# Second layer's qkv bias as two rows of the projection's weight tile

## The diff under test

`qkv_b` is loaded as row 64 of the staging tile of the `c` weights and is centred and split with them. Its low part then lands in row 64 of the low tile, its high part is copied by ACT from row 64 of the staging tile into row 96 of the same low tile. The input's operand for that tile is a new array `xc`: rows 0 to 63 are the high `c` part of `x`, copied by ACT for each image, rows 64 to 127 are 1.0, set once. DVE's two additions become copies.

```diff
-    "load_bqk": [23.52],
...
-    "centre": [-84.806, -58.068, 4.752, 5.814, 10.02, 14.001],
+    "centre": [-84.806, -58.068, 4.752, 5.814],
...
+BIAS_AT, BIAS_HIGH_AT = 64, 96
+BIASES = 9
...
-        bqk = sb("bqk", [ROWS, QK_W])
-        bv = sb("bv", [ROWS, V_W])
...
+        xc = sb("xc", [128, COLS], F32R)
...
-            rows = slice(0, 64 if i else 128)
+            rows = slice(0, BIAS_AT + 1 if i else 128)
             eng.wait_ge(s_w2hi, 2 * n + half + 1)
...
                 sp.dma_start(st[rows, 0:g], qkv_w[a:b, :]).then_inc(s_stage2[i], 16)
+                if i:
+                    sp.dma_start(st[BIAS_AT:BIAS_AT + 1, 0:g], row(qkv_b)).then_inc(s_stage2[i], 16)
...
-                sp.dma_start(bqk[:, :], row(qkv_b[0:QK_W]).to_broadcast([ROWS, QK_W])).then_inc(s_bias, 16)
...
-                sp.dma_start(bv[:, :], row(qkv_b[QK_W:QK_W + V_W]).to_broadcast([ROWS, V_W])).then_inc(s_bias, 16)
...
-                return [(xh[n][:, 0, :], lo_a), (xl[n][:, :], hi_a), (xh[n][:, 1, :], lo_c),
+                c_high = xc[:, :] if n else xh[n][:, 1, :]
+                return [(xh[n][:, 0, :], lo_a), (xl[n][:, :], hi_a), (c_high, lo_c),
                         (xh[n][:, 1, :], hi_c), (xh[n][:, 0, :], hi_a)]
...
-                            pe.wait_ge(s_w2lo, W2_LOWS)
+                            pe.wait_ge(s_w2lo, 2)
+                            pe.wait_ge(s_w2lo_c, 2)
+                            pe.wait_ge(s_w2bias, 2)
+                            pe.wait_ge(s_ident, N_ZEROED)
...
                 nc.scalar.activation(w2[2 * i][rows, cols], stage2[i][rows, cols], ACT.Copy).then_inc(s_w2hi, 1)
+                if i:
+                    nc.scalar.activation(w2[3][BIAS_HIGH_AT:BIAS_HIGH_AT + 1, cols],
+                                         stage2[i][BIAS_AT:BIAS_AT + 1, cols], ACT.Copy).then_inc(s_w2bias, 1)
...
+                if n:
+                    nc.scalar.activation(xc[0:64, :], q_bank((img, name, 0))[0:64, COLS:2 * COLS], ACT.Copy)
...
             def w2_twice():
                 dve.wait_ge(s_w2hi, 2)
+                dve.wait_ge(s_w2lo_c, 2)
...
-                nc.vector.tensor_tensor(qk2[:, r, cols], q_bank(use)[0:ROWS, :], bqk[:, cols],
-                                        ALU.add).then_inc(s_qk2, 1)
+                nc.vector.tensor_copy(qk2[:, r, cols], q_bank(use)[0:ROWS, :]).then_inc(s_qk2, 1)
...
-                nc.vector.tensor_tensor(v2[img % 2][:, r, cols], q_bank(use)[0:ROWS, 0:VCHUNK], bv[:, cols],
-                                        ALU.add).then_inc(s_v2, 1)
+                nc.vector.tensor_copy(v2[img % 2][:, r, cols], q_bank(use)[0:ROWS, 0:VCHUNK]).then_inc(s_v2, 1)
...
+            zeros += [late[BIAS_AT:BIAS_AT + 1, QK_W + V_W:W2_W]]
...
+            nc.gpsimd.memset(xc[64:128, :].bitcast(F32), 1.0).then_inc(s_ident, 1)
```

More of the change, by code:

```diff
@@ L871 @@
 W2_ORDER = [1, 0]
-W2_LOWS = 4
+BIAS_AT, BIAS_HIGH_AT = 64, 96
+BIASES = 9
 W2_HALF = [slice(0, W2_W // 2), slice(W2_W // 2, W2_W)]
@@ L1105, in vit_kernel @@
         s_w2lo = sem("s_w2lo")
+        s_w2lo_c = sem("s_w2lo_c")
+        s_w2bias = sem("s_w2bias")
+        s_aff = sem("s_aff")
         s_wtok_t = sem("s_wtok_t")
@@ L1166, in wtok_pair, with w2_low @@
             return wtok[0:2 * TOK_K, 2 * n:2 * n + 2, :].rearrange("k w e -> k (w e)")
-        def w2_low(eng, n, half):
+        def w2_low(eng, n, half, done):
             i, cols = W2_ORDER[n], W2_HALF[half]
-            rows = slice(0, 64 if i else 128)
+            rows = slice(0, BIAS_AT + 1 if i else 128)
             eng.wait_ge(s_w2hi, 2 * n + half + 1)
             eng.tensor_tensor(w2[2 * i + 1][rows, cols], stage2[i][rows, cols], w2[2 * i][rows, cols].bitcast(F32),
-                              ALU.subtract).then_inc(s_w2lo, 1)
+                              ALU.subtract).then_inc(done, 1)
         def q_bank(use):
@@ L1205, in vit_kernel @@
         x_rows = x.rearrange("n c (i r) w -> n c r i w", r=PATCH)
-        N_ZEROED = 3 + 3 + 4 + 2
+        N_ZEROED = 3 + 3 + 4 + 2 + 2
         N_ZEROED_EARLY = 3 + 3
@@ L1276, in load_w2_rows @@
                     load_w2(0, 0, 128)
-            def load_bqk():
-                sp.dma_start(bqk[:, :], row(qkv_b[0:QK_W]).to_broadcast([ROWS, QK_W])).then_inc(s_bias, 16)
             def load_biases():
-                sp.dma_start(bv[:, :], row(qkv_b[QK_W:QK_W + V_W]).to_broadcast([ROWS, V_W])).then_inc(s_bias, 16)
                 sp.dma_start(bproj[:, :], row(proj_b).to_broadcast([ROWS, DIM])).then_inc(s_bias, 16)
@@ L1318, in _ @@
                     load_w2_rows(i)
-                elif what == "load_bqk":
-                    load_bqk()
                 elif what == "load_biases":
@@ L1638, in turned @@
                 q_full(act, use)
+                if img == 0 and j == 0:
+                    act.wait_ge(s_aff, 1)
                 after(act, s_score, scored("f", img, 2 * (j - 2) + 1))
@@ L1803, in head_means @@
             def head_means(n):
[L1805 to L1812, removed]
+                if n == 2:
+                    dve.wait_ge(s_bias, BIASES * 16)
+                    nc.vector.tensor_scalar(aff[:, 0:2], aff[:, 0:2], float(FD) ** -0.5, None,
+                                            ALU.mult).then_inc(s_aff, 1)
+                    return
+                i = W2_ORDER[n]
+                dve.wait_ge(s_stage2[i], (4 + i) * 16)
+                src, rows = stage2[i], BIAS_AT + 1 if i else 128
                 step(nc.vector.reduce_sum(setup_mean[0:rows, n, :],
@@ L1862, in qk_bias @@
                 q_full(dve, use)
-                if img == 0:
-                    dve.wait_ge(s_centred2, 6)
                 if i == 0:
                     after(dve, s_ft, ev(img - 1, FH, FH - 1))
-                nc.vector.tensor_tensor(qk2[:, r, cols], q_bank(use)[0:ROWS, :], bqk[:, cols],
-                                        ALU.add).then_inc(s_qk2, 1)
+                nc.vector.tensor_copy(qk2[:, r, cols], q_bank(use)[0:ROWS, :]).then_inc(s_qk2, 1)
                 q_free(dve, use, s_qk2, ev(img, 6, i))
@@ L2079, in _ @@
                 else:
-                    w2_low(dve, 1, i)
+                    w2_low(dve, 1, i, s_w2lo)
         @block.gpsimd
@@ L2096, in _ @@
                 nc.gpsimd.memset(z, 0.0).then_inc(s_ident, 1)
+            pool.wait_ge(s_ident, N_ZEROED - 1)
+            nc.gpsimd.memset(xc[64:128, :].bitcast(F32), 1.0).then_inc(s_ident, 1)
             pool.wait_ge(s_ident, N_ZEROED)
@@ L2111, in centre @@
             def centre(n, half):
-                src, rows = (stage2[W2_ORDER[n]], 64 if W2_ORDER[n] else 128) if n < 2 else (bqk, ROWS)
+                src, rows = stage2[W2_ORDER[n]], BIAS_AT + 1 if W2_ORDER[n] else 128
                 pool.wait_ge(s_mean2, n + 1)
@@ L2121, in bias_h1 @@
                 pool.wait_ge(s_h1, ev(img, TILES, 1))
+                if img == 0:
+                    pool.wait_ge(s_bias, BIASES * 16)
                 after(pool, s_out[img % 2], img // 2 * TILES * 16)
@@ L2140, in _ @@
                 else:
-                    w2_low(pool, 0, i)
+                    w2_low(pool, 0, i, s_w2lo_c)
 _WEIGHTS = ["L0_tok_W", "L0_tok_b", "L0_tok_class_token", "L0_tok_pos_embed", "L0_attn_w_q", "L0_attn_w_k",
```

## The program it belongs to

```python
qkv = (x @ qkv_w + qkv_b).reshape(B, N, 3, H, HD)
q, k, v = (qkv[0], qkv[1], qkv[2])
q = _layernorm(q, q_norm_w, q_norm_b)
k = _layernorm(k, k_norm_w, k_norm_b)
attn = jax.nn.softmax(jnp.einsum('bhqd,bhkd->bhqk', q * scale, k), axis=-1)
...
gates = jax.nn.softmax(x @ wg_w, axis=-1)
```

## The kernel as it stood

| before | |
|---|---|
| time, median of 3 | 598.19 us (595.53 to 650.17) |
| profiled execution | 595.55 us |
| its span, slowest of 8 cores | 593.7 us |
| PE busy | 556.3 us (94%) |
| PE busy in 0 to 60 us / 60 to 120 us | 42.80 / 54.95 us |
| PE busy in 180 to 260, 260 to 340, 340 to 420, 420 to 500 us | 78.88, 78.62, 79.78, 80.00 us |
| granted clock in 0 to 60 / 60 to 120 / 180 to 500 us | 0.83 / 0.97 / 1.00 |
| ACT, DVE, POOL busy | 415.1, 380.7, 261.3 us |
| DMA share in 0 to 60 us | 0.87 |

### Profiler output for the unedited kernel

The page is one execution under the profiler, slowest core; times in us unless marked ns, Lnnn a source line. Parts: engine busy times, 40 slices in busy tenths (PEclk is TensorE's granted clock), DMA queues, the critical chain, the costliest instruction groups (busy, mean ns, idle before and its releaser), DMA issues.

```text
span 593.7 us, 12277 instructions; the slowest of 8 cores (592.1 to 593.7 us)
## 1 busy us (share of the span) xinstructions
PE 556.3 (94%) x3894; PEld 479.0 (81%) x3894; DVE 380.7 (64%) x1289; ACT 415.1 (70%) x1248; POOL 261.3 (44%) x240
## 2 busy tenths in 40 slices
PE   5876889999999999999999999999999999999686
PEld 5865778888899877987899778988898888977565
DVE  1735667866586657655785657676676668658741
ACT  3336846897678667797858867788768778885382
POOL 3006433733382427532562326433472348446341
PEclk9886899999999999999999999999999999999798
DMA  8799430040004000040003100030000000000000
GB/s 157 143 127 188 120 81 2 1 81 2 1 2 84 10 1 2 2 92 1 1 2 75 18 2 1 11 81 2 2 2 12 2 1 1 11 2 2 10 2 12
DMA packets 26721, 19.95 MB, mean 34 GB/s; under 512 B 10694, under 2 KB 26075, under 8 KB 26465
## 3 DMA queue, kind: packets, MB, share of 16 engines
q1 hardware_dynamic: 26657, 19.17, 16.3%
HBM read 17.75 MB, written 1.41 MB: 32 GB/s over the span
## 4 chain that ended last, share of the span: by engine, by line
PE 78%; ACT 6%; SPq 5%; DVE 4%; issue 3%; POOL 3%; DMA 1%; POOLq 0%; ACTq 0%; DVEq 0%
PE bank_q L1388 18%; PE bank_t L1527 9%; PE bank_q L1459 7%; PE bank_c L1542 7%; PE bank_s L1516 6%; PE bank_s L1505 6%; PE bank_c L1553 6%; PE bank_q L1366 5%; PE bank_q L1477 5%; PE bank_q L1395 5%; PE bank_q L1468 3%; ACT prob L1655 2%; ACT ximg L1692 1%; DMA late<-in_L_ffn_wg_w 1%; SPq L1244 1%
## 5 line engine op out<-in xcount | busy, mean ns | idle before, releaser
L2108 POOL TENSOR_TENSOR prob<-prob,rec 99x394 f32<-99x394 f32 x160 | 146.8, 922 | 214.6 <-DVE rec L2003 135.3
L1664 ACT ACTIVATE probt<-bank_t 99x396 f32<-99x396 f32 x160 | 77.5, 500 | 31.5 <-PE bank_t L1527 26.9
L1655 ACT ACTIVATE prob<-bank_s,negmax 99x197 f32<-99x197 f32 x192 | 79.5, 426 | 19.2 <-DVE negmax L1989 16.8
L2102 POOL TENSOR_TENSOR ss<-ss,eps_pow 99x12 f32<-99x12 f32 x32 | 73.8, 2313 | 43.2 <-DVE ss L1900 43.0
L1527 PEld LDWEIGHTS bank_t<-ident,prob 99*99 99x99 f32 x640 | 73.1, 168 | 15.5 <-issue 6.8
L1527 PE MATMUL bank_t<-ident,prob 99*99 99x99 f32 x640 | 81.9, 257 | 3.8 <-POOL prob L2108 3.8
L1989 DVE TENSOR_REDUCE negmax<-bank_s 99x2 f32<-99x394 f32 x96 | 51.7, 564 | 31.9 <-PE bank_s L1516 29.1
L1655 ACT ACTIVATE prob<-prob,negmax 99x197 f32<-99x197 f32 x128 | 57.4, 451 | 11.4 <-DVE negmax L1985 10.0
L1979 DVE CUSTOM_DVE_ANT_0 prob<-bank_s,dist 99x197 f32<-99x197 f32 x128 | 41.4, 360 | 22.6 <-PE bank_s L1505 10.8
L1642 ACT ACTIVATE late<-bank_q,aff 128x198 f32<-128x198 f32 x96 | 44.5, 521 | 14.8 <-PE bank_q L1468 14.2
L1542 PE MATMUL bank_c<-probt,values 99*96 99x198 f32 (+1 forms) x256 | 53.9, 335 | 0.7 <-ACT probt L1664 0.6
(11 more groups left out here) (143 smaller groups left out, 1265.3 us busy)
## 6 DMA issues: line engine op xcount, KB each, us to landing
ximg<-in_x SPq DMA_DIRECT2D x24, 196.0 KB, 4.1
ximg<-in_x SPq DMA_DIRECT2D x24, 189.0 KB, 4.9
qk<-in_L_ffn_qkv_w SPq DMA_DIRECT2D x1, 1152.0 KB, 12.1
dist<-dist_ext SPq DMA_DIRECT2D x7, 148.0 KB, 7.2
bqk<-in_L_ffn_qkv_b SPq DMA_DIRECT2D x1, 594.0 KB
out<-h1b SPq DMA_DIRECT2D x8, 74.2 KB
out<-h1b SPq DMA_DIRECT2D x8, 73.5 KB
dist<-in_L_tok_W SPq DMA_DIRECT2D x2, 288.0 KB, 3.9
```

Of the source, the lines that this page charges most:

```text
L1655: ins = nc.scalar.activation(prob[n % 4][:, r, 0:SEQ], a, ACT.Exp, bias=negmax[n % 4][:, r:r + 1], accum_out=psumr[n % 4][:, r:r + 1])
L1664: nc.scalar.activation(probt[n % PROBTS][:, :, :].rearrange("p a n -> p (a n)"), bank_t[n % BANKS_T][0:ROWS, 0:2 * COLS], ACT.Copy).then_i ...
L2102: nc.gpsimd.tensor_tensor(b, a, eps_pow[0:ROWS, 0:n], ALU.pow).then_inc(done, 1)
L2108: nc.gpsimd.tensor_tensor(pr, pr, rec[n % 4][:, :].unsqueeze(2).to_broadcast([ROWS, TILES, SEQ]), ALU.mult).then_inc(s_prob, 1)
```

## Expected

TensorE was taken to bound the kernel after the start (busy 317.3 of 320 us). Start 1.2 + 0.5 + 0.3 = 2.0 us plus images 0.8 us, on 596.9 us, gave 599.7 us; predicted 599.5 us, range 595.5 to 603.5 us.

## On the chip

Change in run time: +0.48%.

| | before | after |
|---|---|---|
| time, median of 20 | 596.35 us | 599.71 us |
| profiled execution: span, slowest of 8 cores | 593.7 us | 598.2 us |
| mean of the 8 cores' spans | 593.0 us | 595.8 us |
| PE busy / ACT busy / DVE busy / POOL busy | 556.3 / 415.1 / 380.7 / 261.3 us | 556.1 / 419.7 / 378.5 / 255.8 us |

The ratio of the times is 1.0048, 95% interval 1.0038 to 1.0059: the change costs 2.9 us (0.0048 x 596.35), with 2.3 to 3.5 us by the interval.

What follows compares the result with a forecast made beforehand.

Steps and rivals of the forecast that it cites:

- TensorE bounds the kernel, so DVE's relief buys nothing: After the start, matmuls unchanged; DVE's 99x384 addition takes 553 ns, a copy 555 ns, so no gain.
- The first copy paid in full, 1.2 us, the second in part, 0.5 us: At the start, ScalarE's two one-row copies, about 1.2 us each, delay the qkt copies: 1.2 + 0.5 us.
- the slack: At the start, exponentials behind the second one-row copy have a little room, so that copy costs only 0.5 us.
- One more DMA issue, 0.3 us: At the start, the added issue in the late group costs up to 0.81 us; 0.3 us was counted.
- 0.1 us an image for the input's copy, 0.8 us in all: In each image, a 0.33 us copy before the input's split; PE mostly has other work, so 0.1 us each.
- The clear slowdown to 611 us: Start slips 3.5 us, eight copies cost 2.7 us, lower TensorE clock 7 us; slower by over 2%: chance 0.05.

Runs made afterwards that it cites:

- both edits: The changed kernel with the two one-row copies moved later and the input's per-image copy done for the first image only: 599.34 us, ratio to before 1.0011.

## Looking back

### Why the prediction was right in its sum

The forecast was a loss of 2.8 us; it came to 2.9 us (ratio 1.0048, interval 1.0038 to 1.0059). The absolute time, 599.5 us in its last line and 599.7 us by its sum, against 599.71 us measured, is closer than the working deserves: the sum started from 596.9 us, where 20 executions of the kernel before gave 596.35 us. The main cause is what the forecast named first: two copies of a single row on ScalarE, 1167 ns each, put between the high parts of the weights and the copies that the first image's attention waits for. Moved some 30 us later in ScalarE's order, with all else kept, they left a ratio of 1.0012 (0.9998 to 1.0027); added alone to the kernel before, they gave 1.0020 (1.0005 to 1.0035). From the landing of the tile's load to the first scaling of probabilities they add 1.84 us on every core (11.4 to 13.25 us).

- **TensorE bounds the kernel, so DVE's relief buys nothing: right.** PE was busy for 556.3 us before and 556.1 us after, and a copy out of PSUM took as long as the addition, 553 ns for 99x384 and 688 ns for 99x512 (the forecast read only the former; the latter are 48 of the 80). The loads, the head means and the centring passes that went away show no gain up to the last image's statistics; from there to the end the mean over the cores is 0.4 us shorter, which is as much as it is in the kernel before with only the two row copies added (0.3 us), so it is no gain of the change either.
- **The first copy paid in full, 1.2 us, the second in part, 0.5 us: right in sum** (1.7 us forecast, 1.84 us measured), **but the slack was misplaced.** The forecast put it at the exponentials. In fact they moved by the whole 2.4 us of both copies (4.63 to 7.01 us behind the high part's start). The slack was at GpSimd: before, its own low parts held the first scaling up to 52.68 us, while ScalarE and DVE were ready some 0.5 us sooner (2.38 us of delay on ScalarE, 1.84 us at the scaling). The size of the slack was a guess. The chain of the kernel before named the engine that came last: GpSimd's 5.24 us of low parts, which begin at 47.47 us, right ahead of the scaling.
- **One more DMA issue, 0.3 us: about 0.25 us, less surely.** The forecast took the price from an issue of another tile (0.81 us at most). The added issue took 3.27 us, but in the kernel before, the issue that came then was as long (3.38 us), so these 3.27 us aren't the row's own price; why one issue there is so long isn't shown. The five issues into the tile kept the queue for 5.5 to 5.6 us, the four before for 5.3 us. From the first of them to the tile's head means it took 12.3 us in the mean of the four kernels that load the row and 12.0 us in the two that don't. When the head means begin scatters too widely between cores to show it (40.68 us in the mean after, 40.92 us before).
- **0.1 us an image for the input's copy, 0.8 us in all: right in sum, not in its spread.** With that copy of 0.33 us left out for all images but the first, the stretch from 73 us into the last image shrank by 0.7 us. Nothing of this arose before about 333 us, 0.2 us between there and 390 us, and 0.5 us between 400 and 450 us. One copy lies in each of these two stretches, so the other four of the six cost nothing that shows. The first image's copy, which was kept, moves PE by 0.2 us.
- **A term that the forecast lacked:** the same stretch is 0.8 us longer than before with those copies gone. The first image's copy makes 0.2 us of it. Some 0.3 us more arise by about 138 us and 0.2 us between 271 and 325 us; what makes them was not found.
- **How the parts add up:** 1.84 us of the row copies, 0.25 us of the issue and 1.5 us (0.7 and 0.8) up to the last image, less 0.4 us at the end, make 3.2 us, where the ratio has 2.9 us and the cores' mean spans differ by 2.7 us. The rest is in the scatter of the landings and of the clock, so the time can't tell the smaller terms apart.
- **The clear slowdown to 611 us did not come** (its own terms, 3.5, 2.7 and 7 us on 596.9 us, make 610 us)**:** the start slipped by some 2.1 us (1.84 and 0.25) and not 3.5, and the copies in the images were not paid in full. The granted clock of the slowest core was 0.83 over the first 60 us and 0.97 over the next 60, before and after.

### What to carry to other kernels

A copy's price on ScalarE went by its elements in a lane and not by its rows: 1159 elements took 1167 ns on one row, 1170 ns on 64 and 1172 ns on 65, and 198 elements on 64 rows took 328 ns. So before folding a small vector into a big tile, look at where its copy stands in the engine's order, and put it behind what others wait for. Here the two copies had 30 us to spare: PE asks for their rows only at the second layer's first projection. And when a step is put ahead of a meeting point of several engines, look for the engine that comes last there at present: the distance of the others to it is the slack, here some 0.5 us of 2.4. The input's copy cost nothing in four images, 0.2 us in one and 0.5 us in another: compare two traces at several places and not only at the ends.

### What the runs showed of the hardware

On one core of eight in each profile but that of the kernel before, the granted clock fell to half (1.2 GHz) for some us around 338 us, behind a wait of PE for ScalarE's late tile, of 1.42 us on core 1 of the kernel after. The other seven cores of that kernel wait 1.38 to 1.41 us there and keep their clock. Stretches of the kernel after, core 1, then core 0 (us, PE, PEld, DVE, ACT and POOL busy, granted clock, DMA share, GB/s):

```profile
336.00:342.00 6.00, 4.69 (x25) 4.10 (x26) 2.29 (x8) 3.10 (x7) 1.37 (x2) 0.72 0.02 4
```

```profile
336.00:342.00 6.00, 4.62 (x41) 3.61 (x39) 3.37 (x13) 4.64 (x15) 1.54 (x2) 1.00 0.01 4
```

In the same 6 us core 1 got 25 matmuls in and core 0 got 41. In the profile with both edits it was core 3, whose matmuls came some 1.5 us later from there to the last image. It fell on core 1, 5, 7, 3 and 7 in five profiles, whatever the kernel. A like drop stands between 65 and 74 us on cores 1, 2 and 3 of the kernel before (on core 3 the granted clock is 0.81 over these 9 us) and on none to three cores of the others; where it costs most, the stretch from the first scaling to the second pair of statistics takes 21.0 us and not 19.5. "TensorE: Matmul & The Clock Gate" of the Trainium skill, section "Part 1: The HAM clock gate (the "warmup" mystery)", has the clock halved behind idle time and given back by activity. The trace agrees in so far as the drop around 338 us stands behind a wait; but nearly the same wait left the other seven cores' clock alone, so the wait by itself doesn't settle it, and what does isn't shown here. The metric is the slowest core's time, so such a drop of 1.5 us, with the scatter of 3 us and more in when a load lands on the cores (38.59 to 41.95 us after), is as large as the effect under study; a short stretch between two events on the same core repeats to 0.03 us on all eight (11.40 to 11.42 us before, 13.24 to 13.26 us after) and tells it apart at once.
